# Two self-attentions of a decoder: the second fill unit of a group goes to the free accumulator half, and the next turns stand directly behind the last scores

## The chip, the cores and the metric

One Trainium2 chip, all 8 NeuronCores. Four cores share one sequence of the batch of two, and each core writes 64 rows of the result. The time is that of the slowest core for one execution, in microseconds (us) on the device. Engines are named TensorE (PE in rows; PEld is its weight load), VectorE (DVE), ScalarE (ACT), GpSimd (POOL) and SyncE (SP), which issues the transfers.

## The reference, cut to what matters

The input is x of shape 2 x 256 x 512, float32. Two decoder layers of three blocks each follow, and every block reads a layer-normalised x and adds its result to x. The two self-attentions, which the kernel calls a0 and a1, are the blocks that the change touches:

```python
# a0: 32 query heads of 16 features, 16 key/value heads
scores = jnp.einsum('bgkqd,bkld->bgkql', q, k) * SCALE
scores = jnp.where(causal, scores, jnp.float32(-jnp.inf))
w = jax.nn.softmax(scores, axis=-1)
out = jnp.einsum('bgkql,bkld->bgkqd', w, v)
...
# a1: 32 heads of 16 features, with ALiBi slopes and an output projection
scores = jnp.einsum('bqhd,bkhd->bhqk', q, k) * scale
scores = scores + alibi[None, :, None, :]
scores = jnp.where(causal[None, None, :, :], scores, jnp.float32(-1000000000.0))
attn = jax.nn.softmax(scores, axis=-1)
out = jnp.einsum('bhqk,bkhd->bqhd', attn, v).reshape(B, S, D)
return jnp.einsum('bsd,od->bso', out, w_out) + b_out
```

The other blocks are a product with the quantised context, a quantised linear layer with GELU, a cross-attention of 32 query and 8 key/value heads of 128 features over context and x, and a linear layer with routed low-rank additions.

## The kernel before

The program is written out by hand for each engine, with semaphores. Each self-attention handles its 32 heads in four groups (g = 0 to 3) of eight heads. `self_order` makes one list of steps for a whole attention, and `self_pe`, `self_act`, `self_dve` and `self_pool` each walk this same list and do their own part of each step. The place of a step in the list is therefore its place in the queue of every engine that has a part in it, and each engine takes its queue strictly in order.

The steps of a group:

- `project` (filled in four `part` steps, one for each chunk of 128 input features) makes keys, values and queries in a bank of PSUM. VectorE adds the bias and stores them (L833 in before).
- `keys` and `queries` (together "split"): ScalarE writes the high bfloat16 parts (L742, L747, L753). `low_k` and `low_q` (together "low"): VectorE writes the low parts (L841, L846 for keys, L852, L853 for queries).
- `turn_k`, `turn_q`, `turn_m`: TensorE transposes the features of keys, of queries, and of queries with the row maxima in place, eight transposes each (L596), and VectorE (L861) or, for `turn_q`, ScalarE (L758) copies the bank out.
- `max`: scores with queries on the partitions (L617, closed by the mask matmuls L529), whose maximum VectorE takes (L869). L876 and L877 write the maxima among the query features, which `turn_m` then turns. There are three of these per group, and they stand one group ahead of the exponentials.
- `exp`: scores with keys on the partitions (L637, L529), whose exponentials ScalarE takes (L765). Four per group (j = 0 to 3).
- `pv`: probabilities times values into one half of `acc` (L659), group g into half g % 2. `gather` (ScalarE, L772) copies the half out, `turn_o` transposes it (L670), VectorE divides by the sums (L884, L888; in a0 also L894). In a1 `turn_att` (L678, copy L776) and `out` (L686) follow.

While a group's scores and exponentials run, TensorE fills time with other units, two per group, two parts at each j: `project` steps of later groups, and the `value` and `key` units of the cross-attention (L927 to L929), which ScalarE and VectorE empty (L946 and L950 for values, L987 for keys). A unit's first part comes at j = 0 or j = 2, its last at j = 1 or j = 3.

PSUM has eight banks: four are the two `pair` tensors of the scores, two are the ring `TB` (rows say `turn`), two are the halves `OB` of `acc`. Every fill unit and every turn takes the next bank of the ring of two; `ring_free` makes TensorE wait until the step two places before it in the ring was emptied. The scores take the two pairs in turn (`fill_free`), and wait for the maximum or exponential two score steps earlier.

At the end of a group (j = 3) the list has: `exp`, two parts of the second unit, `pv`, in a1 `turn_att`, the low step (a1), then the turns of keys and queries of group g + 2, then `turn_m` of group g + 1, and then the scores of the next group.

## Time and profile before

| | us |
|---|---|
| runs (median 319.19) | 319.19, 317.82, 342.93 |
| the profiled execution: its time | 319.8 |
| its span, core 0, the slowest | 318.0 |
| spans of the 8 cores | 311.2 to 318.0 |
| TensorE matmul busy | 279.7 (88%) |
| VectorE busy | 181.3 (57%) |
| ScalarE busy | 164.2 (52%) |
| GpSimd busy | 98.0 (31%) |

The span runs from the first to the last instruction of a core; the run's time is 1.8 us more. In rows of a timeline the columns are start (us), busy time (us), engine, line and operation, output and inputs by the program's names, shape, count, and in brackets the idle time of the engine just before, with what ended it. A row "x16" merges sixteen instructions. A matmul row ends when its last result is written, so the following row can begin before it ends. `room` and `kv` are the two large SBUF tensors in which most operands lie.

### The profile page before, as it was taken

Reading aid. Unit: us, or ns where it says so; the run is one execution under the profiler, and the core shown is the slowest. Engines: PE = TensorE matmul, PEld = TensorE weight load, DVE = VectorE, ACT = ScalarE, POOL = GpSimd, SP = SyncE. Lnnn points to the kernel's source line nnn. Section 1 sums busy time; section 2 is a strip of 40 time slices with the busy share of each in tenths; the row PEclk is TensorE's granted clock in tenths of the full one; section 3 lists DMA queues with packets and bytes.
Section 4 is the critical chain, followed back from the end, with each engine's and each line's share of the span. In section 5 each row is a group of like instructions: output and inputs, shape, how many; then the busy total and the mean of one; then the engine's idle time right before and its main releaser. Section 6 shows DMA issues by size and latency. Waiting matters only on the chain.

```text
span 318.0 us, 6062 instructions; the slowest of 8 cores (311.2 to 318.0 us)
## 1 busy us (share of the span) xinstructions
PE 279.7 (88%) x2352; PEld 156.3 (49%) x2374; DVE 181.3 (57%) x387; ACT 164.2 (52%) x331; POOL 98.0 (31%) x152
## 2 busy tenths in 40 slices
PE   6968789898669898679999899999889999999985
PEld 2424355444324455345554445564455766666543
DVE  3563866694478785756655115356646576566222
ACT  1144265545444774454467534655856766777311
POOL 3116581442646888413002220550500000000000
PEclk9968979998998999999999999999999999999998
DMA  6774999910000000000090004560013588312000
GB/s 175 195 289 137 310 295 336 224 70 1 2 0 2 0 0 0 3 2 0 14 382 6 0 2 177 221 246 20 1 49 129 221 309 307 90 59 121 3 0 17
DMA packets 7514, 35.09 MB, mean 110 GB/s; under 512 B 1342, under 2 KB 1726, under 8 KB 4798
## 3 DMA queue, kind: packets, MB, share of 16 engines
q1 hardware_dynamic: 7486, 34.71, 32.4%
q8 instruction: 19, 0.31, 0.4%
q14 instruction: 9, 0.07, 0.1%
HBM read 34.58 MB, written 0.13 MB: 109 GB/s over the span
## 4 chain that ended last, share of the span: by engine, by line
PE 65%; DVE 12%; POOL 7%; ACT 6%; DMA 5%; issue 4%; SPq 1%; DVEq 0%; ACTq 0%; POOLq 0%
DMA kv<-in_a_w 5%; PE acc L1440 5%; PE turn L928 4%; PE turn L927 4%; PE turn L1373 4%; PE pair L529 3%; PE acc L927 3%; DVE nmax L869 3%; PE turn L929 3%; PE acc L928 3%; PE acc L929 3%; PE turn L596 3%; PE turn L1410 3%; PE turn L565 3%; PE acc L659 3%
## 5 line engine op out<-in xcount | busy, mean ns | idle before, releaser
L765 ACT ACTIVATE room<-pair 128x768 f32<-128x768 f32 x32 | 25.6, 811 | 30.7 <-PE pair L529 30.6
L710 POOL TENSOR_TENSOR LOW<-kv,HIGH 128x256 bf16<-128x256 f32 x40 | 26.3, 691 | 46.5 <-ACT HIGH L704 46.5
L869 DVE TENSOR_REDUCE nmax<-pair 128x4 f32<-128x1024 f32 (+1 forms) x24 | 29.2, 1224 | 16.5 <-PE pair L529 16.4
L1599 ACT ACTIVATE room<-pair,xnb,cq 128x768 f32<-128x768 f32 x16 | 15.9, 996 | 13.2 <-DVE xnb L1817 13.2
L728 POOL TENSOR_TENSOR room<-room 128x256 bf16<-128x256 f32 x24 | 16.1, 707 | 17.0 <-ACT room L722 17.0
L1271 POOL TENSOR_TENSOR cq<-ssq,neghalf 128x2 f32<-128x2 f32 x8 | 5.6, 701 | 51.0 <-DVE ssq L1806 51.0
L565 PE MATMUL turn<-kv,XT 128*128 128x512 f32 x32 | 18.0, 708 | 3.4 <-DMA kv<-in_a_w 3.1
L928 PE MATMUL turn<-LOW,HIGH 128*128 128x512 bf16 x48 | 18.2, 379 | 2.1 <-DVE osc L888 1.1
L1034 POOL TENSOR_SCALAR ssk<-ssk 128x4 f32<-128x4 f32 x12 | 2.8, 232 | 53.4 <-ACT room L995 52.9
L596 PE MATMUL turn<-identb,room 128*128 128x128 bf16 x176 | 14.2, 231 | 4.5 <-DVE room L833 1.3
L929 PE MATMUL turn<-HIGH,LOW 128*128 128x512 bf16 x47 | 17.8, 379 | 0.0
L1613 ACT COPY room<-turn 128x1024 bf16<-128x1024 bf16 x16 | 16.2, 1015 | 2.7 <-PE turn L1410 2.5
L1827 DVE SCALAR_TENSOR_TENSOR room<-room,xri 128x768 bf16<-128x768 f32 x16 | 16.1, 1013 | 2.8 <-ACT room L1606 2.7
L1815 DVE TENSOR_REDUCE xmx<-pair 128x1 f32<-128x768 f32 x16 | 15.2, 952 | 3.3 <-PE pair L929 3.3
L1440 PE MATMUL acc<-room 128*64 128x512 f32 x64 | 15.5, 605 | 0.6 <-ACT room L1620 0.6
L861 DVE COPY room<-turn 128x512 f32<-128x512 f32 x14 | 9.7, 689 | 11.0 <-PE turn L596 10.8
L596 PEld LDWEIGHTS turn<-identb,room 128*128 128x128 bf16 x176 | 11.3, 104 | 9.3 <-issue 3.1
L927 PE MATMUL turn<-HIGH 128*128 128x512 bf16 x41 | 15.6, 381 | 0.1
L758 ACT COPY room<-turn 128x1024 bf16<-128x1024 bf16 x8 | 8.0, 1013 | 14.3 <-PE turn L596 14.3
L1606 ACT ACTIVATE room<-room,xri 128x768 bf16<-128x768 f32 x16 | 14.9, 946 | 0.0
L617 PE MATMUL pair<-room 64*128 64x128 bf16 x192 | 9.6, 218 | 6.0 <-issue 2.8
L659 PE MATMUL acc<-room 128*32 128x256 f32 (+1 forms) x256 | 14.6, 349 | 0.1
(279 smaller groups left out, 689.6 us busy)
## 6 DMA issues: line engine op xcount, KB each, us to landing
room<-in_x_wq SPq DMA_DIRECT2D x8, 1024.0 KB, 5.7
room<-in_x_wo SPq DMA_DIRECT2D x8, 1024.0 KB, 5.4
kv<-in_wkv SPq DMA_DIRECT2D x8, 512.0 KB, 15.3
room<-in_a_w SPq DMA_DIRECT2D x4, 768.0 KB, 15.2
kv<-in_a_w SPq DMA_DIRECT2D x2, 512.0 KB, 7.6
kv<-in_a_w SPq DMA_DIRECT2D x1, 1024.0 KB, 15.8
kv<-in_ctx_t SPq DMA_DIRECT2D x2, 512.0 KB, 15.9
kv<-in_ctx_n SPq DMA_DIRECT2D x1, 1024.0 KB, 9.5
```

The lines of the kernel that those rows point to most:

```text
L565: mm = nc.tensor.matmul(TB[b][:, 0:nw * P].rearrange("p (m f) -> p m f", m=nw), XT[:, c, t * P:(t + 1) * P], W0[:, st, c, :, :], start=(c ...
L596: mm = nc.tensor.transpose(TBb[b][:, o:o + P], src[:, t, pr * 2 * EXT:(pr + 1) * 2 * EXT], identb[:])
L659: mm = nc.tensor.matmul(OB[g % 2][j * VW:(j + 1) * VW, cols + kt * P:cols + T * P], VX[:, st % 3, kt * HG + 4 * half + j, :], PE32[:, (4 * ...
L710: sub = nc.gpsimd.tensor_tensor(LOW[:, at_], STG[:, n % STAGES, o:o + STEP], HIGH[:, at_], ALU.subtract)
L728: sub = nc.gpsimd.tensor_tensor(W1P[n][:, 1, o:o + STEP], w[:, o:o + STEP], W1P[n][:, 0, o:o + STEP], ALU.subtract)
L765: nc.scalar.activation(PE32[:, q % RING], pair[f % 2][:].rearrange("p (h k) -> p h k", h=2)[:, :, 0:WID], ACT.Exp).then_inc(s.exps.sem, 1)
L869: nc.vector.tensor_reduce(dst, pair[f % 2][:].rearrange("p (e x k) -> p e x k", e=2, k=w), AX.X, ALU.max, negate=True).then_inc(s.max.sem, 1)
L927: nc.tensor.matmul(dst, high, mhigh, start=start, stop=False)
L928: nc.tensor.matmul(dst, high, mlow, start=False, stop=False)
L929: return nc.tensor.matmul(dst, low, mhigh, start=False, stop=stop)
L1440: mm = nc.tensor.matmul(OB[1][half * ROWS:(half + 1) * ROWS, :], OT[:, h % 2, o:o + ROWS], WOs[h % 3][:, 2 * half + j, :], start=(h == 0 a ...
L1613: nc.scalar.copy(PXT[:, (3 * h + i) % 6].rearrange("p k a n -> p (k a n)"), TBb[x_bank(("pt", h, i))]).then_inc(x_pta, 1)
```

## The change

Four things change in the list, and the banks with it:

- The turns of keys and queries of group g + 2 move from the end of the group to directly behind its last `exp` (j = 3).
- `turn_m` of group g + 1 moves from the start of that group to j = 3 of group g, behind the third part of the second unit. The unit's last two parts, in which a turn now stands, and `pv` come later than before.
- In a1, `split_at` goes from 2 to 1: `keys` and `queries` of group g + 2 come at j = 1, `low_k` and `low_q` at j = 2, one j earlier each. In a0 they keep their places.
- The second unit of a group (its first part comes behind `exp` 2) is filled in the half of `acc` that the group ahead used, `OB[(g + 1) % 2]`, and no longer in the ring. `acc_free` waits until that group's outputs were gathered. The first `pv` of group g + 1 waits until the unit was emptied. The ring so has one step fewer per group, which shifts the banks of the others.

```diff
-    split_at = 0 if na > 1 else 2
+    split_at = 0 if na > 1 else 1
...
     for g in range(G):
-        if g > 0:
-            order.append(("turn_m", g))
         for j in range(HG // 2):
...
             order.append(("exp", g, j))
+            if j == 3 and g + 2 < G:
+                order.extend(prepare(g + 2, "turn"))
             order.extend(fill[:1])
+            if j == 3 and g + 1 < G:
+                order.append(("turn_m", g + 1))
             if item and j % 2:
                 order.extend(fill[1:] + [item])
...
                 order.extend(prepare(g + 2, "split" if j == split_at else "low"))
             order.extend(extras.get((g, j), []))
-        if g + 2 < G:
-            order.extend(prepare(g + 2, "turn"))
...
+                self.in_acc = {}
+                for i, item in enumerate(self.order):
+                    if item[0] == "part" and item[2] == 0:
+                        at_ = [o for o in self.order[:i] if o[0] == "exp"][-1:]
+                        if at_ and at_[0][2] == 2:
+                            self.in_acc[item[1]] = at_[0][1]
+                self.ring = [i for i in filled if i not in self.in_acc]
...
+            def home(self, item):
+
+                if item in self.in_acc:
+                    return OB[(self.in_acc[item] + 1) % 2]
+                return TB[self.bank(item)][:]
+
+            def filled_ahead(self, g):
+
+                return [i for i, at_ in self.in_acc.items() if at_ == g - 1]
...
+            def acc_free(item):
+                g = s.in_acc[item]
+                if g > 0:
+                    pe.wait_ge(*s.gathered(g))
+                elif s is a1:
+                    pe.wait_ge(*kv_emptied(kv_last(3, 4)))
...
                 if kind == "part":
                     _, filled, c = item
-                    b = ring_free(filled) if c == 0 else s.bank(filled)
+                    if c == 0:
+                        (acc_free if filled in s.in_acc else ring_free)(filled)
+                    bank = s.home(filled)
...
                         if g >= 2:
                             pe.wait_ge(*s.gathered(g - 1))
+                        for ahead in s.filled_ahead(g):
+                            pe.wait_ge(*s.emptied(ahead))
```

Every other line of the diff puts `s.home(item)` or `bank` where the ring bank was named.

How the queues of the engines change is seen in the rows of instructions in program order. The line numbers of the changed kernel are higher; L596, L617, L637 and L659 of before are L623, L644, L664 and L688 in it.

First TensorE at the end of a1's group 0. Here `turn<-room,XT` are the parts of the unit `project` (3, 0), `acc<-room` is `pv`, and `pair` are scores. Before:

```order
L637 MATMUL pair<-room 128x128 x6
L529 MATMUL pair<-maskk,identb 64x2x64 x4
L927 MATMUL turn<-room,XT 128x384
L928 MATMUL turn<-room,XT 128x384
L929 MATMUL turn<-room,XT 128x384
L927 MATMUL turn<-room,XT 128x384
L928 MATMUL turn<-room,XT 128x384
L929 MATMUL turn<-room,XT 128x384
L659 MATMUL acc<-room 32x256 x4
L659 MATMUL acc<-room 32x128 x4
L596 MATMUL turn<-identb,room 128x128 x24
L617 MATMUL pair<-room 128x128 x8
```

And now:

```order
L547 MATMUL pair<-maskk,identb 64x2x64 x4
L623 MATMUL turn<-identb,room 128x128 x16
L956 MATMUL acc<-room,XT 128x384
L957 MATMUL acc<-room,XT 128x384
L958 MATMUL acc<-room,XT 128x384
L623 MATMUL turn<-identb,room 128x128 x8
L956 MATMUL acc<-room,XT 128x384
L957 MATMUL acc<-room,XT 128x384
L958 MATMUL acc<-room,XT 128x384
L688 MATMUL acc<-room 32x256 x4
L688 MATMUL acc<-room 32x128 x4
L644 MATMUL pair<-room 128x128 x8
```

Sixteen turns moved ahead of both parts and of `pv`, eight between the parts, and the unit is now written to `acc`.

Then VectorE at the end of a0's group 1. L950 empties the second unit (a value unit), L898 is a step of the context's quantisation, L861 copies `turn_m` out, and L869 is the maximum of the next scores. Before:

```order
L950 TENSOR_TENSOR kv<-turn,kv 128x512
L898 TENSOR_SCALAR kv<-kv 128x2048
L861 COPY room<-turn 128x512
L869 TENSOR_REDUCE nmax<-pair 128x2x4
L908 TENSOR_REDUCE wab<-kv 128x1
```

And now, where L890 is that copy, L979 empties the unit, L927 is the quantisation and L898 the maximum:

```order
L890 COPY room<-turn 128x512
L979 TENSOR_TENSOR kv<-acc,kv 128x512
L927 TENSOR_SCALAR kv<-kv 128x2048
L898 TENSOR_REDUCE nmax<-pair 128x2x4
L937 TENSOR_REDUCE wab<-kv 128x1
```

The copy moved from behind the emptying and the quantisation to ahead of them.

Last VectorE at the end of a1's group 0, from the split of the row maxima (L876, L877) to the copies of the turns (L861). L833 stores the second unit, L841 to L853 write the low parts. Before:

```order
L876 CAST room<-nmax 128x16
L877 TENSOR_TENSOR room<-nmax,room 128x16
L833 TENSOR_TENSOR room<-turn,room 128x3x128
L841 TENSOR_SCALAR room<-albb 128x16x3
L846 TENSOR_TENSOR room<-room 128x16x16
L852 MEMSET room 128x16x2
L853 SCALAR_TENSOR_TENSOR room<-room 128x16x16
L861 COPY room<-turn 128x512 x2
```

And now, the same operations under their new lines:

```order
L905 CAST room<-nmax 128x16
L906 TENSOR_TENSOR room<-nmax,room 128x16
L870 TENSOR_SCALAR room<-albb 128x16x3
L875 TENSOR_TENSOR room<-room 128x16x16
L881 MEMSET room 128x16x2
L882 SCALAR_TENSOR_TENSOR room<-room 128x16x16
L890 COPY room<-turn 128x512 x2
L862 TENSOR_TENSOR room<-acc,room 128x3x128
```

The storing of the unit moved from ahead of the low parts to behind the copies of the turns.

## Rows read from the trace of the kernel before

**Rows 1.** The head of the page: the span and its core.
```profile
span 318.0 us, 6062 instructions; the slowest of 8 cores (311.2 to 318.0 us)
```

**Rows 2.** The page's chain that ended last, share of span by engine.
```profile
PE 65%; DVE 12%; POOL 7%; ACT 6%; DMA 5%; issue 4%; SPq 1%; DVEq 0%; ACTq 0%; POOLq 0%
```

**Rows 3.** Timeline of TensorE, core 0, a0: starts, busy, idle before.
```profile
46.73 0.40 PE L617 MATMUL pair<-room 64*128 64x128 bf16 x8 [0.28 <-issue]
...
58.83 1.07 PE L596 MATMUL turn<-identb,room 128*128 128x128 bf16 x16 [0.61 <-DVE kv L950]
60.60 0.40 PE L617 MATMUL pair<-room 64*128 64x128 bf16 x8 [0.70 <-issue]
...
67.71 0.38 PE L700 MATMUL turn<-wab,ones 128*128 128x1 f32 x2 [0.25 <-DVE kv L950]
...
74.30 0.62 PE L596 MATMUL turn<-identb,room 128*128 128x128 bf16 x8 [0.62 <-DVE kv L950]
75.71 0.34 PE L637 MATMUL pair<-room 64*128 64x128 bf16 x6 [0.79 <-DVE room L861]
...
83.96 0.63 PE L670 MATMUL turn<-ident,room 128*128 128x128 f32 x4 [1.60 <-ACT room L772]
```

**Rows 4.** Timeline of TensorE, core 1, from a0's third end to its last turns.
```profile
69.86 0.34 PE L637 MATMUL pair<-room 64*128 64x128 bf16 x6 [0.79 <-DVE room L861]
...
77.10 0.63 PE L670 MATMUL turn<-ident,room 128*128 128x128 f32 x4 [1.60 <-ACT room L772]
```

**Rows 5.** Timeline of VectorE, core 0, a0's second end.
```profile
58.08 0.69 DVE L950 TENSOR_TENSOR kv<-turn,kv 128x512 bf16<-128x512 f32 x1 [1.68 <-ACT kv L946]
58.69 1.22 DVE L898 TENSOR_SCALAR kv<-kv 128x2048 f32<-128x2048 f32 x1
59.94 0.69 DVE L861 COPY room<-turn 128x512 f32<-128x512 f32 x1
61.38 1.23 DVE L869 TENSOR_REDUCE nmax<-pair 128x8 f32<-128x1024 f32 x1 [0.75 <-PE pair L529]
```

**Rows 6.** Timeline of TensorE, core 0, a1's three group ends.
```profile
147.81 0.34 PE L927 MATMUL turn<-room,XT 128*128 128x384 bf16 x1
...
150.44 1.15 PE L596 MATMUL turn<-identb,room 128*128 128x128 bf16 x16 [0.69 <-DVE room L846]
...
152.74 0.40 PE L617 MATMUL pair<-room 64*128 64x128 bf16 x8 [0.28 <-issue]
...
158.75 0.30 PE L529 MATMUL pair<-maskk,identb 64*64 64x128 bf16 x4
...
161.33 0.39 PE L927 MATMUL turn<-HIGH 128*128 128x512 bf16 x1
...
163.79 1.25 PE L596 MATMUL turn<-identb,room 128*128 128x128 bf16 x16
...
166.18 0.40 PE L617 MATMUL pair<-room 64*128 64x128 bf16 x8 [0.38 <-issue]
...
177.87 0.61 PE L596 MATMUL turn<-identb,room 128*128 128x128 bf16 x8
179.27 0.34 PE L637 MATMUL pair<-room 64*128 64x128 bf16 x6 [0.79 <-DVE room L861]
```

**Rows 7.** Timeline of VectorE, core 0, a1's first and second end.
```profile
147.33 0.23 DVE L877 TENSOR_TENSOR room<-nmax,room 128x16 bf16<-128x16 f32 x1
149.10 0.56 DVE L833 TENSOR_TENSOR room<-turn,room 128x384 f32<-128x384 f32 x1 [1.53 <-PE turn L929]
...
149.87 0.42 DVE L846 TENSOR_TENSOR room<-room 128x256 bf16<-128x256 f32 x1
...
161.21 0.42 DVE L846 TENSOR_TENSOR room<-room 128x256 bf16<-128x256 f32 x1
```

**Rows 8.** Timeline of ScalarE, core 0: the gather in a1's second group.
```profile
158.06 0.58 ACT L772 COPY room<-acc 128x512 f32<-128x512 f32 x1 [1.08 <-PE acc L659]
```

**Rows 9.** Windows, core 0: us, TensorE busy (count), granted clock, DMA share, GB/s.
```profile
77.00:78.00 1.00, 1.00 (x17) 0.50 0.02 8
147.00:194.00 47.00, 43.13 (x486) 1.00 0.18 69
```

More of the change, by code:

```diff
@@ L464, in __init__ @@
                 kinds = ("turn_k", "turn_q", "turn_m", "turn_o", "turn_att", "colsum", "weight_sum")
-                self.ring = [i[1] if i[0] == "part" else i for i in self.order
-                             if i[0] in kinds or (i[0] == "part" and i[2] == 0)]
+                filled = [i[1] if i[0] == "part" else i for i in self.order
+                          if i[0] in kinds or (i[0] == "part" and i[2] == 0)]
+                self.in_acc = {}
[5 more added lines that the diff above has]
+                self.ring = [i for i in filled if i not in self.in_acc]
                 self.fills = [i for i in self.order if i[0] in ("max", "exp")]
@@ L564, in self_pe @@
                                 pe.wait_ge(s.w_rest, 16)
-                            mm = nc.tensor.matmul(TB[b][:, 0:nw * P].rearrange("p (m f) -> p m f", m=nw),
+                            mm = nc.tensor.matmul(bank[:, 0:nw * P].rearrange("p (m f) -> p m f", m=nw),
                                                   XT[:, c, t * P:(t + 1) * P], W0[:, st, c, :, :], start=(c == 0),
@@ L572, in self_pe @@
                             w = W1P[st].rearrange("p a (c f) -> p a c f", c=C)
-                            mm = split_product(TB[b][:, 0:nw * P], XTH[:, c, t * P:(t + 1) * P],
+                            mm = split_product(bank[:, 0:nw * P], XTH[:, c, t * P:(t + 1) * P],
                                                XTL[:, c, t * P:(t + 1) * P], w[:, 0, c], w[:, 1, c], c == 0, c == C - 1)
@@ L577, in self_pe @@
                         pe.wait_ge(piece_low, 6)
-                        mm = project_chunk(TB[b][:], 1, *CTX_V[filled[1]], c)
+                        mm = project_chunk(bank, 1, *CTX_V[filled[1]], c)
                     else:
-                        mm = project_chunk(TB[b][:], 0, *CTX_K[filled[1]], c)
+                        mm = project_chunk(bank, 0, *CTX_K[filled[1]], c)
                     if c == C - 1:
@@ L787, in self_act @@
                     act.wait_ge(*a0.proj(G // a0.na * T))
-                    value_high(TB[s.bank(item)][:], *CTX_V[n]).then_inc(cv_high, 1)
+                    value_high(s.home(item), *CTX_V[n]).then_inc(cv_high, 1)
                 elif kind == "key":
                     act.wait_ge(*s.low(s.low_at(("low_q", G - 1))))
-                    key_copy(act, ("proj_k", item[1]), TB[s.bank(item)][:])
+                    key_copy(act, ("proj_k", item[1]), s.home(item))
                 elif kind == "key_norm":
@@ L833, in self_dve @@
                     nc.vector.tensor_tensor(NAT[:, st % 2, 0:nw, t * P:(t + 1) * P],
-                                            TB[s.bank(item)][:, 0:nw * P].rearrange("p (m f) -> p m f", m=nw),
+                                            s.home(item)[:, 0:nw * P].rearrange("p (m f) -> p m f", m=nw),
                                             row.rearrange("p (m f) -> p m f", m=nw), ALU.add).then_inc(s.nat.sem, 1)
@@ L921, in self_dve @@
                     dve.wait_ge(cv_high, VALUES.index(n) + 1)
-                    value_low(TB[s.bank(item)][:], *CTX_V[n]).then_inc(cv_low, 1)
+                    value_low(s.home(item), *CTX_V[n]).then_inc(cv_low, 1)
         def split_product(dst, high, low, mhigh, mlow, start, stop):
```

## The prediction

> **What bounds the kernel now.** I began with the page: its head gives a span of 318.0 us on the slowest core [rows 1], and the chain that ended last is 65% TensorE, 12% VectorE and 6% ScalarE [rows 2]. So this is a TensorE program that stops at certain places, and a stop is worth its length only if nothing else arrives late. The change touches the two self-attentions alone, a0 (about 20 to 85 us) and a1 (about 125 to 193 us). In TensorE's timeline of both, the long stops all lie at the same place: the end of a group of heads, where the features of the next groups are turned. The six ends are three in a0 [rows 3] and three in a1 [rows 6].
>
> The reader should see three kinds of wait there. Before the turns of a0's second and third group TensorE waits 0.61 and 0.62 us for the VectorE operation (L950) that empties a fill unit's bank. Behind the turns it waits for the copies of what it has turned (0.70 "issue", 0.79 for L861). And in a1's first end it waits 0.69 us for L846, which writes the low parts of the keys; that is no wait for a bank.
>
> A stop's real length is more than the printed idle. Sixteen turns take 1.07 us and eight take 0.62 [rows 3], so eight more cost 0.45, sixteen 0.9 and twenty-four 1.35; the time from the first turn to the next scores beyond that is lost:
> - a0, first end: 0.28 printed [rows 3].
> - a0, second: 0.61, and 60.60 - 58.83 - 0.9 = 0.87; together 1.5.
> - a0, third: 0.62, and 75.71 - 74.30 - 0.45 = 0.96; together 1.6.
> - a1, first: 0.69, and 152.74 - 150.44 - 1.35 = 0.95; together 1.64 [rows 6].
> - a1, second: 166.18 - 163.79 - 1.35 = 1.04.
> - a1, third: 179.27 - 177.87 - 0.45 = 0.95.
>
> In all 7.0 us. The change adds no matmul, copy or transfer; all it can move is this sum.
>
> **The change, part by part.** (1) The next turns now stand directly behind the last scores, ahead of two parts of the fill unit and ahead of the probabilities times values (pv). Two parts take 1.1 us in a1's first group, and the pv run 0.8 (my estimate from the gap of 2.63 between 147.81 and 150.44 less the wait of 0.69 and the parts) [rows 6]. That is about as long as a copy by ScalarE with its start, so behind the turns nothing is left to wait for. (2) turn_m comes between the two parts, one part behind turn_k, so the copy of turn_k out of the same bank has passed. (3) The second unit accumulates in the free half of acc, so the turns need no bank from it, and the waits for L950 go.
>
> *a0, first end.* No unit is filled there; only pv moves behind the turns. It covers the 0.28: **0.3**.
>
> *a0, second end.* TensorE gets all 1.5 back, but VectorE does not. Its order there is L950 (58.08), L898 (58.69), L861, and the maximum L869 of the third-next scores at 61.38 [rows 5]. In the new order L861 goes first, into time in which VectorE idled. But the unit's last part now stands behind sixteen turns, 0.9 later, less the 0.3 won before, so L950 begins at 58.7 and L898 at 59.3. L898 occupies VectorE 1.25 (58.69 to 59.94), and L869 begins at 60.55, not 61.38. From there VectorE is full up to L950 of the next unit, and TensorE still waits for that at 67.71 [rows 3]. So 0.83 in all, of which **0.55** is new; the other 1.0 of TensorE's gain turns into a wait of scores for L869 before 63.
>
> *a0, third end.* No maximum follows, so the whole **1.6** comes back. The next thing after it are exps, pv and turns in a chain that runs to the end of a0; the late pieces' split on ScalarE and GpSimd and the normalisation on VectorE hang on that same chain, so they come earlier with it.
>
> *a1, first end.* TensorE reaches the place of the turns at 147.81 [rows 6]. Low keys are no longer queued behind the emptying of the projection: VectorE was idle from 147.56 to 149.10 [rows 7]. In the new order it can start at 147.56; I allow 0.3 for the small operation ahead of L846, and from the start of L846 to the first turn the trace has 0.57 (149.87 to 150.44). So turn_k starts at 148.43: a new stop of 0.62. The queries' part is written right behind and, by my estimate, holds turn_q another 0.1. Returned: 1.64 - 0.7 = **0.95**. The high parts of keys and queries move ahead of an exp on ScalarE and delay it by about 0.9; its result is first needed at the next group's scores, over 3 us later, so I cost it at nothing.
>
> *a1, second end.* Low keys keep their place, behind the maximum and the normalising of the outputs. L846 starts at 161.21 [rows 7], so turn_k may start at 161.78, but TensorE is there at 161.33 [rows 6]: 0.45 of new stop, and the queries' part again some 0.1. Returned: 1.04 - 0.55 = **0.5**.
>
> *a1, third end.* Nothing but turn_m, whose input is long ready: **0.95**.
>
> *The new wait.* The first part of an accumulator unit waits until the other group's outputs were gathered. Queued behind it on TensorE are the whole unit, the next scores and turns. In a1's second group the gather runs from 158.06 to 158.64 [rows 8], and the scores ahead of the first part run until 159.05 [rows 6], so it is covered by 0.4; where the cover goes, each such place costs what the gather is late. I take nothing. pv's new wait for an emptied unit is a whole group old when it is asked.
>
> Sum: 0.3 + 0.55 + 1.6 + 0.95 + 0.5 + 0.95 = 4.85, taken as **4.9 us**. The profiled run took 319.8, 1.8 more than its span; the median shown is 319.19. I start from 319.5, between them, and come to **314.6 us**.
>
> A rule speaks for more than this sum. What the rows show is that only two of the six stops are waits for a bank (L950), and that one is a wait for low keys [rows 3, 6]. The Trainium skill, page "Perfetto Trace Analysis", section "Optimization Strategy", says that the same gap repeating on the engine that should be full can mean that buffers in SBUF or PSUM are too few. If that held for all six, the third bank would give all 7.0 back: 312.5. By that rule the trace agrees for two of the six.
>
> **The rivals.**
> *All 7.0 returned (312.5).* For it: VectorE idles in a1, so low keys might come early enough. Against: L846 in a1's second end keeps its place, and VectorE is full behind L869 in a0. Chance 0.08.
>
> *The clock stays up at the end of a0 (313.6).* From the scores behind the third end to the last turns core 0 takes 83.96 - 75.71 = 8.25 us [rows 3], core 1 77.10 - 69.86 = 7.24 [rows 4]. Core 0 was granted 0.50 there, 1.2 GHz, in 77 to 78 [rows 9], after the two stops of 0.62 and 0.79. With these gone it might stay at 2.4 GHz: 1.0 more. Against: core 1 had the same two stops and kept its clock. Chance 0.10.
>
> *Low keys come no earlier in a1 (316.6).* If L846 is ready at 150.44 as before, the first end has 2.63 of stop at its front in place of 1.64 behind: 1.0 lost, not 0.95 won; total 2.9. Against: VectorE's idle stretch. Chance 0.08.
>
> *Nothing moves (319.5).* Another engine or a transfer ends last behind each attention. Against: no transfer runs late in a0, and the chain there is TensorE's own. Chance 0.03.
>
> *Slower (320.4).* Where the turns wait for low keys, TensorE stops with two parts and pv queued behind it, and its clock could fall in a1, which it does not now (1.00 from 147 to 194) [rows 9]. One such fall costs 1.0 in some 8 us (8.25 against 7.24) [rows 3, 4]. Over the 47 us from 147 to the end of a1 that is 5.9, which takes back 4.9 and 1.0 more; it decides from about 40 us of such a clock. Against it: the new stops are shorter than those removed. Chance 0.05. The Trainium skill, page "TensorE: Matmul & The Clock Gate", section "A second HAM failure mode: psum-queue depth-cycling", tells of such a swing where TensorE idles briefly between groups that go through the banks; a third bank adds to such cycling. In a0 the row of 0.50 agrees in direction.
>
> **How the numbers follow.** The sum as worked out has the other 0.66, and its own range is 313.3 to 316.0: every term may miss by 0.3, and cores differ in where their clock is low. 312.4 to 317.3 takes in the other cases but the last two. 2%, about what a measurement of this kernel can tell from no change, is 6.4 us, below 313.1. All of the first rival and part of the second lie there: faster 0.12. Slower by over 2% needs more than the slow case gives: 0.02. Within 2%: 0.86.
>
> **What would show it.** In a0's third end and a1's third end no idle of TensorE before or behind the turns. In a0's second, L869 starting about 1.2 behind L898, and a new wait of scores for it of about half a microsecond. In a1's first and second end a stop of 0.4 to 0.7 before the turns put down to L846's line, and none behind. Time from the first turn of a0's second end to the first scores of the next group under 3 us. I am wrong if those stops exceed 1 us, if the first part of a unit in acc waits for the gather, or if the span from the first scores of a1 to its last output shortens by less than 1.5 us.

## The result and the profile after

The changed kernel takes 313.56 us (median of 4 runs, 313.08 to 314.12), the kernel before 319.41 (median of 4: 319.19, 317.82, 342.93, 319.64); their ratio is 0.9843, with a 95% interval of 0.9808 to 0.9878. So it is faster, by less than 2%. In some executions of the kernels here several cores run at a mean granted clock of 0.91 or less throughout, where the others have 0.95 or more, and take 10 us and more longer (by its length the one of 342.93 us is such a one); the ratio leaves such executions out, and spans and sections below are those of the other, undisturbed cores. The profiled execution took 314.12 us; the rows below are from its page and its core 1. Code that the diff pushed down has new line numbers: L596 of before is L623, L617 is L644, L637 is L664, L846 is L875, L861 is L890, L869 is L898, L898 is L927, L950 is L979, L772 is L801.

The head of the page, its row of TensorE, and the chain that ended last (these answer to [rows 1, 2]):

```profile
span 312.3 us, 6089 instructions; the slowest of 8 cores (307.0 to 312.3 us)
...
PE 283.9 (91%) x2374; PEld 157.1 (50%) x2374; DVE 182.5 (58%) x387; ACT 164.6 (53%) x331; POOL 97.8 (31%) x152
...
PE 69%; DVE 15%; ACT 4%; DMA 4%; issue 3%; POOL 2%; SPq 1%; DVEq 0%; ACTq 0%; POOLq 0%
```

TensorE is now 91% busy and holds 69% of the chain (65% before). Its timeline in the first self-attention, with the ends that [rows 3] show for the kernel before:

```profile
40.39 2.72 PE L623 MATMUL turn<-identb,room 128*128 128x128 bf16 x24
43.04 0.86 PE L688 MATMUL acc<-room 128*32 128x256 f32 x16
43.83 0.40 PE L644 MATMUL pair<-room 64*128 64x128 bf16 x8
...
53.05 0.62 PE L623 MATMUL turn<-identb,room 128*128 128x128 bf16 x8
...
56.13 0.40 PE L644 MATMUL pair<-room 64*128 64x128 bf16 x8
...
59.08 0.40 PE L644 MATMUL pair<-room 64*128 64x128 bf16 x8 [0.31 <-DVE nmax L898]
...
64.14 0.38 PE L729 MATMUL turn<-wab,ones 128*128 128x1 f32 x2 [0.61 <-DVE kv L979]
...
68.51 0.61 PE L623 MATMUL turn<-identb,room 128*128 128x128 bf16 x8
...
70.49 0.34 PE L664 MATMUL pair<-room 64*128 64x128 bf16 x6
...
77.73 0.63 PE L699 MATMUL turn<-ident,room 128*128 128x128 f32 x4 [1.60 <-ACT room L801]
```

All three ends are clean: turns, the last parts (not shown), pv (L688) and the next scores follow without a bracket. What is new are two waits inside the group behind the second end, 0.31 and 0.61 us. VectorE's timeline says why:

```profile
56.07 0.69 DVE L979 TENSOR_TENSOR kv<-acc,kv 128x512 bf16<-128x512 f32 x1 [0.57 <-ACT kv L975]
56.68 1.22 DVE L927 TENSOR_SCALAR kv<-kv 128x2048 f32<-128x2048 f32 x1
57.81 1.22 DVE L898 TENSOR_REDUCE nmax<-pair 128x8 f32<-128x1024 f32 x1
58.94 2.28 DVE L937 TENSOR_REDUCE wab<-kv 128x1 f32<-128x2048 f32 x1
61.14 1.22 DVE L930 TENSOR_SCALAR room<-kv 128x2048 bf16<-128x2048 f32 x1
62.27 1.22 DVE L898 TENSOR_REDUCE nmax<-pair 128x4 f32<-128x1024 f32 x1
63.40 0.68 DVE L979 TENSOR_TENSOR kv<-turn,kv 128x512 bf16<-128x512 f32 x1
```

It has no idle time from 56.07 to 64.1 us. The maximum L898, for which the scores at 59.08 wait, stands behind L927; L979, for which L729 waits, stands behind L937 and L930.

In the second self-attention (compare [rows 6]) the first and second end have a stop ahead of the turns and none behind; the third has none:

```profile
143.72 1.15 PE L623 MATMUL turn<-identb,room 128*128 128x128 bf16 x16 [0.44 <-DVE room L875]
...
147.00 0.40 PE L644 MATMUL pair<-room 64*128 64x128 bf16 x8
...
153.25 0.39 PE L956 MATMUL acc<-HIGH 128*128 128x512 bf16 x1
...
156.04 1.15 PE L623 MATMUL turn<-identb,room 128*128 128x128 bf16 x16 [0.39 <-DVE room L875]
...
169.90 0.61 PE L623 MATMUL turn<-identb,room 128*128 128x128 bf16 x8
...
172.25 0.34 PE L664 MATMUL pair<-room 64*128 64x128 bf16 x6
```

The gather of the outputs by ScalarE, on which the accumulator unit's first part (153.25) has its new wait, was over by 152.91:

```profile
152.32 0.59 ACT L801 COPY room<-acc 128x512 f32<-128x512 f32 x1 [1.08 <-PE acc L688]
```

### The profile page after: what moved, and what is told of

The parts are those of the page before. It is cut to its first block, busy times and chain, and to the rows that moved or that the text cites. A ratio compares the mean times of both kernels' runs of the same rounds, so it can differ in the third digit from the quotient of the medians.

```text
span 312.3 us, 6089 instructions; the slowest of 8 cores (307.0 to 312.3 us)
## 1 busy us (share of the span) xinstructions
PE 283.9 (91%) x2374; PEld 157.1 (50%) x2374; DVE 182.5 (58%) x387; ACT 164.6 (53%) x331; POOL 97.8 (31%) x152
## 4 chain that ended last, share of the span: by engine, by line
PE 69%; DVE 15%; ACT 4%; DMA 4%; issue 3%; POOL 2%; SPq 1%; DVEq 0%; ACTq 0%; POOLq 0%
PE acc L956 5%; PE acc L1469 5%; PE acc L957 5%; PE acc L958 5%; DVE nmax L898 4%; DMA qs<-in_m_scales 4%; PE turn L956 4%; PE turn L1402 4%; PE turn L958 3%; PE turn L957 3%; PE turn L623 3%; PE turn L1439 3%; PE pair L547 3%; PE acc L688 3%; PE pair L715 2%
## 5 line engine op out<-in xcount | busy, mean ns | idle before, releaser
L898 DVE TENSOR_REDUCE nmax<-pair 128x4 f32<-128x1024 f32 (+1 forms) x24 | 29.2, 1223 | 18.7 <-PE pair L547 18.6
L1642 ACT COPY room<-turn 128x1024 bf16<-128x1024 bf16 x16 | 16.2, 1016 | 2.7 <-PE turn L1439 2.5
L623 PE MATMUL turn<-identb,room 128*128 128x128 bf16 x176 | 14.4, 234 | 2.5 <-DVE room L862 1.3
L623 PEld LDWEIGHTS turn<-identb,room 128*128 128x128 bf16 x176 | 11.8, 105 | 7.4 <-issue 3.7
L1439 PE MATMUL turn<-identb,room 128*128 128x128 bf16 x192 | 14.4, 219 | 0.2 <-DVE room L1863 0.2
L1024 ACT ACTIVATE room<-room 128x128 f32<-128x128 f32 x48 | 14.2, 298 | 0.2
L644 PE MATMUL pair<-room 64*128 64x128 bf16 x192 | 9.7, 220 | 4.7 <-ACT room L787 1.8
L890 DVE COPY room<-turn 128x512 f32<-128x512 f32 x14 | 9.6, 689 | 7.2 <-PE turn L623 7.0
L688 PE MATMUL acc<-room 128*32 128x256 f32 (+1 forms) x256 | 13.7, 332 | 0.1
L1439 PEld LDWEIGHTS turn<-identb,room 128*128 128x128 bf16 x192 | 12.0, 98 | 3.3 <-ACT room L1642 1.9
L956 PE MATMUL acc<-room,kv 128*128 128x256 bf16 x48 | 13.1, 273 | 0.0
```

The lines of the kernel that those rows point to most:

```text
L623: mm = nc.tensor.transpose(TBb[b][:, o:o + P], src[:, t, pr * 2 * EXT:(pr + 1) * 2 * EXT], identb[:])
L688: mm = nc.tensor.matmul(OB[g % 2][j * VW:(j + 1) * VW, cols + kt * P:cols + T * P], VX[:, st % 3, kt * HG + 4 * half + j, :], PE32[:, (4 * ...
L898: nc.vector.tensor_reduce(dst, pair[f % 2][:].rearrange("p (e x k) -> p e x k", e=2, k=w), AX.X, ALU.max, negate=True).then_inc(s.max.sem, 1)
L956: nc.tensor.matmul(dst, high, mhigh, start=start, stop=False)
L1439: mm = nc.tensor.transpose(TBb[b][:, o:o + P], src[:, h % 2, j, (2 * i + kk) * P:(2 * i + kk + 1) * P], identb[:])
L1642: nc.scalar.copy(PXT[:, (3 * h + i) % 6].rearrange("p k a n -> p (k a n)"), TBb[x_bank(("pt", h, i))]).then_inc(x_pta, 1)
```

## A yardstick for the experiments

The experiments are compared by sections of TensorE's timeline, not by totals. Totals decide little here: the shortest execution of e1 took 315.49 us where 317.0 was expected, that of e3 317.86 where 316.2 was. A section runs from a group's first scores to the next group's and holds the end named over it. The last of each self-attention begins 0.33 us later, at the mask matmuls that close those first scores, and runs to the start of the last turn of outputs: in the rows above from 56.46 (L547, behind the scores at 56.13) to 77.73, 21.27 us. Where the clock is full, each comes out the same within about 0.02 us on the cores of a run; e8's first column is the exception (12.60, but 12.41 and 12.54 on two cores). In us:

```
                      a0 2nd end  a0 3rd end | a1 1st   a1 2nd   a1 3rd |  sum
before                  13.87       22.02    | 11.97    13.44    22.09  | 83.39
after                   12.31       21.27    | 10.83    13.02    21.23  | 78.66
e1  a0 only             12.30       21.27    | 11.97    13.45    22.09  | 81.08
e2  accumulator only    13.27       21.33    | 11.97    13.44    22.09  | 82.10
e3  order only          13.88       22.29    | 10.88    13.89    22.13  | 83.07
e4  e3 in a1, all in a0 12.31       21.27    | 10.88    13.89    22.13  | 80.48
e6  L937 earlier        12.30       20.23    | 10.83    13.02    21.23  | 77.61
e8  turn_m late         12.60       22.27    | 10.93    13.20    22.28  | 81.28
e9  low parts ahead     12.31       21.27    | 10.36    13.02    21.24  | 78.20
e11 ... of outputs, too 12.31       21.27    | 10.36    12.48    21.24  | 77.66
e12 e6, e11, L927 later 12.31       19.97    | 10.36    12.48    21.24  | 76.36
e13 e3, ring exchanged  13.88       22.29    | 10.88    13.04    21.28  | 81.37
```

## Experiments: which part of the change does it

**One self-attention alone.** The second keeps the order and the banks of before.

```diff
-    split_at = 0 if na > 1 else 1
+    split_at = 0 if na > 1 else 2
...
-            if j == 3 and g + 2 < G:
+            if not (na == 1) and j == 3 and g + 2 < G:
...
-                        if at_ and at_[0][2] == 2:
+                        if na > 1 and at_ and at_[0][2] == 2:
```

> a0 as in the changed kernel, a1 as before. Theory: the six ends add up, and a0's three give 0.3 + 0.6 + 1.6 = 2.5 of the whole, which the rest of the program does not swallow: about 317.0 us (ratio 0.992), and a1's ends show 0.69, 0.38 and 0.79 of idle as before. Rival: GpSimd and VectorE behind a0 end last, and a0's gain is lost there: 319.4 (1.000). Other rival: nearly all of the gain is a0's: 314.5.

Measured: the first self-attention's sections are those of the changed kernel, the second's those of before, to 0.01 us. The two gains (2.31 us, and 2.42 for the rest of the way to the changed kernel) add up and don't touch each other.

**The accumulator alone**, in the order of before.

```diff
-    split_at = 0 if na > 1 else 1
+    split_at = 0 if na > 1 else 2
...
+        if g > 0:
+            order.append(("turn_m", g))
...
-            if j == 3 and g + 2 < G:
-                order.extend(prepare(g + 2, "turn"))
...
-            if j == 3 and g + 1 < G:
-                order.append(("turn_m", g + 1))
...
+        if g + 2 < G:
+            order.extend(prepare(g + 2, "turn"))
```

> The second units go to acc, the order of the list stays as before. Theory: only the waits for L950 ahead of the turns are the bank's. VectorE's queue then gates: in a0's second end the maximum follows the copy of turn_m at 60.6 instead of 61.4 (0.75), in the third the copy of turn_m stands behind the emptying and exp comes 0.7 earlier; a1 gives nothing. Total 1.4: 318.0 us (0.9955). Rival, too few banks cause all six stops: all 7.0 come back, 312.4 (0.978). Second rival, the bank is worth nothing by itself: 319.4.

Measured: 0.60 and 0.69 us in the first self-attention, nothing in the second; 0.75 and 0.7 had been expected. Only the waits for the bank went. So of the change's 4.73 us in these sections a third bank by itself is worth 1.29.

**The order alone**, everything in the two turn banks. It is not quite the order of the change: the turns stand behind both last parts of the unit, not ahead of them and between them.

```diff
-            if j == 3 and g + 2 < G:
-                order.extend(prepare(g + 2, "turn"))
...
-            if j == 3 and g + 1 < G:
-                order.append(("turn_m", g + 1))
...
+            if j == 3:
+                order.extend((prepare(g + 2, "turn") if g + 2 < G else []) + ([("turn_m", g + 1)] if g + 1 < G else []))
...
-                        if at_ and at_[0][2] == 2:
+                        if False and at_ and at_[0][2] == 2:
```

> The ring as before, no unit in acc; at a group's end the turns stand behind both parts of the unit and ahead of pv (they can't stand between the parts, whose bank is of the ring). Theory: pv covers the copies, but in a0 the turns still wait 0.6 for L950's operation, so a0 gives 0.3 + 0.1 + 0; in a1 the parts stand ahead of the turns and cover the low keys, so the stops before turn_k vanish and turn_q waits some 0.4 for the unit's emptying: 1.3 + 0.6 + 0.95 = 2.85. Total 3.2: 316.2 us (0.990). Rival, the free bank is what makes the new order work: under 1.0, 318.5 or more.

Measured: 1.09 us won in the second self-attention's first end, but 0.45 lost in its second and nothing won in its third. In the first self-attention nothing was won in the second end, and 0.27 lost in the third. In sum 0.32 us are left of the change's 4.73, where 3.2 had been expected: the expectation missed, and the rival (under 1.0) has the size. TensorE's timeline in the second self-attention, core 4:

```profile
158.78 1.07 PE L621 MATMUL turn<-identb,room 128*128 128x128 bf16 x16 [0.72 <-ACT room L1014]
160.19 0.62 PE L621 MATMUL turn<-identb,room 128*128 128x128 bf16 x8 [0.34 <-DVE room L888]
...
173.31 0.62 PE L621 MATMUL turn<-identb,room 128*128 128x128 bf16 x8 [0.72 <-ACT room L1014]
```

L1014 is ScalarE's copy of the fill unit out of its bank. The turn directly behind the unit wants that bank.

**The order alone in the second self-attention, the whole change in the first.**

```diff
-            if j == 3 and g + 2 < G:
+            if na > 1 and j == 3 and g + 2 < G:
...
-            if j == 3 and g + 1 < G:
+            if na > 1 and j == 3 and g + 1 < G:
...
+            if na == 1 and j == 3:
+                order.extend((prepare(g + 2, "turn") if g + 2 < G else []) + ([("turn_m", g + 1)] if g + 1 < G else []))
...
-                        if at_ and at_[0][2] == 2:
+                        if na > 1 and at_ and at_[0][2] == 2:
```

> a0 as in the changed kernel; a1 with the ring and the turns behind both parts and ahead of pv. Theory: a0's 2.5 plus a1's 2.85 = 5.3, some 0.4 more than the changed kernel: 314.1 us against 319.4, ratio 0.983. a1's first end shows no wait for low keys, but one of some 0.4 for L833's operation before turn_q. Rival: in a1 the accumulator bank carries the gain, and this is 1 us or more behind the changed kernel: 315.5 or more (0.988).

Measured: 1.8 us behind the changed kernel, as the rival had it. That seemed to say that the accumulator carries the gain in the second self-attention. But the two turn banks are given out in alternation, and moving the turns had also changed which bank a turn gets. The next run tells the two apart.

**The order alone with one exchange**: in the second self-attention the turn of outputs comes ahead of the last fill unit. The edit of the order alone, and:

```diff
+            turn_first = na == 1 and j == 2 and 4 * g + j - LAG >= 4 and (4 * g + j - LAG) % 4 == 0
+            if turn_first:
+                order.append(("turn_o", (4 * g + j - LAG) // 4 - 1))
             order.extend(fill[:1])
...
-            if q >= 4 and q % 4 == 0:
+            if q >= 4 and q % 4 == 0 and not turn_first:
```

> The kernel with the order alone (the turns directly behind the unit, everything in the two turn banks, nothing in the accumulator), with one place exchanged in the second self-attention: the turn of outputs stands ahead of the group's last fill unit instead of behind its first part, so that the turn behind the unit alternates onto the outputs' bank and not onto the unit's own. My theory (what that kernel lost in the second and third end is the turn waiting for the bank of the unit right ahead of it, which ScalarE empties behind an exp: 0.72 us at 158.78 and at 173.31 on core 4): the third end gets back 0.7 us, 22.13 becomes 21.3 to 21.5 us, and the second end 0.4 to 0.7 us, 13.89 becomes 13.2 to 13.5 us, where the turn of queries still waits 0.2 us for that bank. Rival (two banks are too few for that order whatever the turn of it, and only the accumulator brings the gain): the stop moves to another turn and both sections stay within 0.2 us.

Measured: 13.89 became 13.04 and 22.13 became 21.28 us. TensorE, core 4, has these turns now:

```profile
154.87 0.61 PE L624 MATMUL turn<-identb,room 128*128 128x128 bf16 x8
155.76 1.13 PE L624 MATMUL turn<-identb,room 128*128 128x128 bf16 x16 [0.28 <-ACT room L1017]
...
168.55 0.61 PE L624 MATMUL turn<-identb,room 128*128 128x128 bf16 x8
```

With no unit in the accumulator this kernel has 45.20 us in the three sections where the changed kernel has 45.08 and the kernel before 47.50. In the second self-attention, then, turns ahead of pv and the earlier splits give 2.3 of 2.4 us without the accumulator, which only saves them from the wrong alternation. How much of the first end's gain is the earlier splits' no run tells. In the first self-attention, where nothing was exchanged, the same alternation stands against the order alone; on core 1 of this run a turn waits for the unit (L980), for 1.40 us in the second end and as long in the third:

```profile
52.14 1.07 PE L624 MATMUL turn<-identb,room 128*128 128x128 bf16 x16 [1.40 <-DVE kv L980]
```

Whether an exchange there would replace the accumulator too was not tried.

**turn_m late**: the last turn at the start of the next group, as before the change.

```diff
     for g in range(G):
+        if g > 0:
+            order.append(("turn_m", g))
...
-            if j == 3 and g + 1 < G:
-                order.append(("turn_m", g + 1))
```

> The changed kernel, but the turn of the third kind (that of the queries with the maxima, 8 matmuls, line 623) stands at the start of the next group again, as before the change; the unit in the accumulator and the earlier turns of keys and queries stay. My theory: its copy on VectorE (0.69 us, with a handover on both sides 1.3 us) is hidden behind the last outputs and the first scores where there are such, so the first and second ends of each self-attention lose 0 to 0.4 us, and at the third ends, where no turn of queries follows and only one turn is left, the 0.75 us (first) and 0.86 us (second) that the change brought are lost again: 21.27 to 22.0 us, and 21.23 to 22.1 us; in all 1.6 to 2.4 us longer. Rival (the gain of the third ends comes from the bank, not from that turn's place): 21.3 and 21.2 stay within 0.2 us. Second rival: every end needs it, then each of the six loses 0.6 us or more, 3.6 us in all.

Measured: 1.00 and 1.05 us lost in the two third ends, 0.29, 0.10 and 0.18 in the others, 2.6 in all, a little more than expected. The wait for the copy is back where only one turn is left, for instance in the second self-attention (core 1):

```profile
172.56 0.61 PE L623 MATMUL turn<-identb,room 128*128 128x128 bf16 x8
173.96 0.34 PE L664 MATMUL pair<-room 64*128 64x128 bf16 x6 [0.79 <-DVE room L890]
```

## Experiments: what the change left

**The sum of absolute weights a group earlier.**

```diff
-    (1, 3): [("quantise_ctx", 1), ("split", 6)], (2, 0): [("weight_abs",), ("quantise_ctx", 2)],
+    (1, 3): [("quantise_ctx", 1), ("split", 6)], (1, 0): [("weight_abs",)], (2, 0): [("quantise_ctx", 2)],
```

> The changed kernel with one thing more: VectorE's sum of absolute weights (line 937, 2.28 us on core 1 at 58.94) stands in group 1 behind its first exp instead of ahead of group 2's, a stretch in which VectorE has gaps of 1.24 and 1.29 us. My theory (the piece of the change that TensorE did not get back in the first self-attention is VectorE's queue, full from 56.07 to 64.1 us): the idle times of 0.31 us behind line 898 at 59.08 and of 0.61 us behind line 979 at 64.14 go, and the third group of the first self-attention gets about 0.9 us shorter (21.27 us from its first scores to its last turn of outputs become 20.3 to 20.5; 12.31 us of the group ahead stay, or grow by up to 0.3 if the copy of line 890 is late). Rival (those idle times only stand for the same wait elsewhere, for instance ScalarE or the DMA of weights): the two sections keep 12.31 and 21.27 within 0.2 us. The second self-attention stays 10.65, 10.83, 13.02, 21.23.

Measured: 21.27 became 20.23 us, 1.04 less. The wait of 0.61 is gone; that of 0.31 for L898 stayed (I had expected it to go too), since L927, ahead of that maximum, had not moved. Core 1:

```profile
57.06 0.40 PE L644 MATMUL pair<-room 64*128 64x128 bf16 x8 [0.31 <-DVE nmax L898]
```

**Low parts ahead of the split of the maxima**, in the second self-attention. `split_max` is a new function that holds the two operations of that split (L905 and L906 of the changed kernel).

```diff
-                    if r == 2:
+                    if r == 2 and not (na == 1 and 0 < g < G - 1):
+                        split_max(g)
...
+                    if na == 1 and 1 < g:
+                        split_max(g - 1)
```

> The changed kernel with two short VectorE operations (lines 905 and 906, the maxima cut in two halves) placed behind the low parts of the next keys and queries (lines 870 to 882) in the second self-attention's first and second ends, instead of ahead of them; same work. My theory (the new stops of 0.44 us at 143.72 and 0.39 us at 156.04, which the prediction priced at 0.7, are this queue of VectorE): both stops go, as the low keys are then ready at about 143.1 and 155.4 us, and the turn that needs the maxima, 1.4 us behind, does not wait for them: 10.83 becomes 10.35 to 10.5 us and 13.02 becomes 12.6 to 12.75 us, about 0.8 us in all. Rival: the turns only wait one place later, for the maxima or for the copy (line 890), and both sections stay within 0.15 us. The first self-attention stays 12.31 and 21.27 us.

Measured: the first end's stop is gone (10.36 us, 0.47 less); the second's is not, against the expectation. VectorE, core 1, in the second end:

```profile
147.00 1.22 DVE L909 TENSOR_REDUCE nmax<-pair 128x4 f32<-128x1024 f32 x1 [0.79 <-PE pair L547]
148.69 0.26 DVE L918 RECIPROCAL rinv<-turn 128x16 f32<-128x16 f32 x1 [0.47 <-PE turn L699]
148.98 0.42 DVE L922 TENSOR_TENSOR room<-turn,rinv 128x256 f32<-128x256 f32 x1
149.32 0.20 DVE L879 TENSOR_SCALAR room<-albb 128x48 bf16<-128x48 bf16 x1
149.62 0.42 DVE L884 TENSOR_TENSOR room<-room 128x256 bf16<-128x256 f32 x1
```

The split had only filled a gap of 0.47 in which VectorE waits for the turn of outputs; L918 and L922 still stand ahead of the low keys (L884).

**Low parts ahead of those two as well.** A new step `msplit` calls `split_max`.

```diff
+            if na == 1 and g + 2 < G and j == 2:
+                order.extend(prepare(g + 2, "low"))
...
+            if na == 1 and g + 2 < G and j == 2:
+                order.append(("msplit", g + 1))
```

> As the run before with the low parts ahead, but in the second self-attention the low parts of the next keys and queries now stand directly behind the last maxima on VectorE, ahead of the outputs' two operations (0.26 and 0.42 us) too, and the maxima are cut in two behind those. My theory: the 0.39 us stop that stayed in the second end (in the run before, the turn at 150.19 still waited for the low keys, which had come to stand behind those two operations) is the same queue: now it goes, and 13.02 us become 12.6 to 12.75 us; the first end keeps its 10.36 us. Rival: the turn of the queries, 0.5 us behind, then waits for the bank that the outputs' operation empties, and the section stays within 0.15 us of 13.02 us. The third ends and the first self-attention stay as they are.

Measured: 12.48 us, 0.54 less, somewhat more than expected, and no bracket ahead of the turns or behind them (core 1):

```profile
150.92 1.07 PE L629 MATMUL turn<-identb,room 128*128 128x128 bf16 x16
```

**Both gains together, and L927 behind the maximum; and the changed kernel on the same chip.** The edit of the run before, and:

```diff
-    (1, 3): [("quantise_ctx", 1), ("split", 6)], (2, 0): [("weight_abs",), ("quantise_ctx", 2)],
+    (1, 3): [("split", 6)], (1, 0): [("weight_abs",)], (2, 0): [("quantise_ctx", 1), ("quantise_ctx", 2)],
```

> The changed kernel with the three VectorE reorderings together: the sum of absolute weights a group earlier (measured: 1.04 us), the low parts ahead of the other short operations in the second self-attention (0.47 us in the first end, 0.35 us expected in the second), and line 927 (1.22 us) behind the first maxima of group 2 of the first self-attention instead of ahead of them (expected: the 0.31 us wait for line 898 goes, 20.23 becomes 19.9 to 20.0 us). My theory (these waits are VectorE's queue and nothing else bounds those stretches): sections of 12.31 and 19.95, and 10.36, 12.65 and 21.23 us, together 2.1 to 2.3 us under the changed kernel, so near 311.3 us where that has 313.56. Rival: one gap closed opens another or the clock of TensorE falls for the fewer idle times, and less than 1 us is left.

> The changed kernel itself, for a comparison on one chip: 12.31 and 21.27, 10.83, 13.02 and 21.23 us in the sections, 1.6% under the kernel before.

Measured: at full clock every section as expected or, in the second end of the second self-attention, shorter (12.48 us), in sum 2.30 us under the changed kernel. Its two shortest executions took 311.6 and 312.92 us, where 311.3 had been expected. But the spans of the undisturbed cores fell by less: 307.18 us (mean of 50) against 308.24 (mean of 40; kernel before 313.67, 64), and the mean clock of those cores is 0.971 against 0.981. That is 1.06 us, nearly what the rival said. The rest was lost at the start of the second self-attention. Windows of core 2, first of this kernel, then of the changed kernel on the same chip:

```profile
120.00:140.00 20.00, 15.56 (x147) 8.45 (x146) 10.43 (x20) 8.71 (x11) 7.52 (x12) 0.77 0.01 2
```

```profile
120.00:140.00 20.00, 15.62 (x189) 8.95 (x188) 13.24 (x23) 12.20 (x16) 7.61 (x12) 1.00 0.01 2
```

The same busy time holds 147 matmuls, not 189: the granted clock is 0.77, a mix of the full and the half level. The section ahead of the first end takes 10.65 us at full clock; in this run it takes 11.9 us on four and 11.4 on the other two undisturbed cores. The first end's takes 12.6 or 12.7 instead of 10.36 on those four, and 10.36 on those two. The sum of absolute weights alone a group earlier has the first of these, too (11.5 to 12.4 us on five of its eight cores), but its spans still fell by what its section gave: 307.12 us, a mean of 16 cores on another chip. What the clock goes by here stays open.

**The low parts alone, timed.**

> The changed kernel with only the reordering of the short VectorE operations in the second self-attention (the low parts of the next keys and queries directly behind the last maxima), timed. Sections as measured before: 12.31, 21.27, 10.36, 12.48, 21.24 us. My theory: as nothing else moves and the clock of TensorE does not fall for it, its cores' spans lie 1.0 us under those of the changed kernel (308.24 us, a mean over cores), at 307.2 us. Rival: as in the run with all three reorderings, the clock takes half of it or more back, 307.7 us or above.

Measured: a mean span of 307.33 us (40 cores) with a clock of 0.978, 0.9 us under the changed kernel's 308.24 and, with two reorderings fewer, nearly as good as the run of all. So each gain kept about its size alone, and of the 2.30 us together less than half stayed. Where all its cores were undisturbed it took 312.65 and 311.98 us, the changed kernel 313.49 and 311.76: totals do not separate them. Both are ahead of the kernel before (315.52 to 319.55 us).

## Why the prediction was right, and where a term was off

The prediction said 314.6 us; 313.56 was measured. By its terms, at full clock:

- *First self-attention.* First end 0.3: the bracket of 0.28 is gone (row 43.83). The clock changes level in that group, so its section has no one length: 11.16 us before as a mean of the eight cores, 10.42 and 10.73 in the two profiles of the changed kernel, 0.4 to 0.7 less. Second end 0.55, third 1.6: measured 1.56 and 0.75. The sum is 2.31, against 2.15. The mechanism (TensorE is free, VectorE is not) was right. The prediction books VectorE's price of 1.0 to the second end, though by its own words the wait comes behind it ("before 63"); laid out by sections it says 1.5 and 0.6 to 0.65, which is close. The section of the second end has its whole stop back, and VectorE's debt shows behind it, as 0.31 at 59.08, the wait for the maximum put at half a microsecond, and 0.61 at 64.14, where 0.25 had been [rows 3]. The run with L937 moved took back 1.04 us: the cap of VectorE was real, and larger than any single bracket. L898 began 1.13 us behind L927, near the 1.25 worked out. From the first turn to the next scores it took 3.08 us, not under 3.
- *Second self-attention.* 0.95, 0.5 and 0.95 predicted; 1.14, 0.42 and 0.86 measured, 2.42 against 2.40. The stops ahead of the turns are 0.44 and 0.39 us by L875, where 0.7 and 0.55 were allowed. The brackets alone are too short a price: with these waits taken away the sections got 0.47 and 0.54 us shorter, so the second was allowed rightly and the first 0.2 too high. (In the second end the sixteen turns take 1.15 us, and 1.07 once the wait is gone.)
- *The waits costed at nothing.* The gather ended 0.34 us ahead of the part that waits for it, close to the 0.4 worked out. The delayed exp cost nothing that shows in a section.
- *What the prediction gave no thought to* is that the order alone would change the alternation of the two banks. As the change puts the unit elsewhere, this did not touch the sum, but it is what the accumulator is for in the second self-attention. Saying that the waits for a bank are two of six was right for the kernel before (1.29 us measured) and incomplete for the new order.

The rivals. All 7.0 returned: no, 4.7 in the five sections, with the low keys and VectorE as the two limits named. The rule of the Trainium skill's page "Perfetto Trace Analysis", section "Optimization Strategy", that the same gap repeating can mean too few buffers, holds for 1.29 us of it. The clock at the end of the first self-attention: five of eight cores had 23.0 us there before, 1.0 more than at full clock; all eight have 21.27 after. Core 1's window is

```profile
70.00:78.00 8.00, 5.90 (x111) 3.40 (x104) 2.93 (x5) 6.28 (x9) 1.76 (x3) 1.00 0.01 3
```

But four of the eight cores then needed 48.1 us for what lies between the self-attentions, where one did before (48.2; 45.9 to 46.5 on the others), and a fifth had a lowered clock at the start of the second self-attention (11.68 and 12.03 us for the sections that take 10.65 and 10.83; granted clock 0.78 from 124 to 136 us on core 0). As a mean of the eight cores, the stretch from the first scores of the last group to those of the second self-attention got 0.8 us shorter, and 0.75 of that is the order's. So that rival's 1.0 us came and was lost again behind it. Sections give 4.7, with the first end's 0.3 5.0, which is the 1.57% of the ratio. The medians differ by 5.85, and the mean span of the undisturbed cores on one chip by 5.43 (313.67 to 308.24 us). What lies beyond 5.0 is within the first end's 0.4 to 0.7 and the scatter between runs; no run assigns it. Slower by the clock: it did not fall with the new stops on core 1, whose granted clock is 1.00 from 143 to 185 us, and core 0's low stretch began ahead of them. Nor did the third bank lower the clock over the program: on one chip the mean of the undisturbed cores is 0.981 against 0.977 for the kernel before. (That rival's own sum is 320.5, not 320.4.)

## What to carry to other kernels

When a pair of buffers used in turn serves several kinds of work, moving one kind also changes who gets which buffer; before adding a buffer, exchange two neighbours in the cycle and see whether the wait goes. A gain on one engine is worth what its partner's queue allows, so read the partner's timeline for a stretch without idle time and look there for an operation that may stand anywhere else. Put the producer of what the main engine wants next directly behind the last thing it wanted, ahead of work that is due later, even where that work is short.

## What I had not expected of the hardware

Sections of several microseconds repeat to 0.02 us across cores and chips (21.27, 13.02, 21.23), so changes of a tenth can be read from one profile while totals scatter by 2. And removing 2.30 us of waits lowered the spans by 1.06 us only. All six undisturbed cores of the profiled execution had a lowered clock at the start of the second self-attention, where no core of the changed kernel's profile on that chip had it, with the order on TensorE unchanged throughout. Core by core it is not settled by the kernel: in the changed kernel's first profile one of eight cores has it, and so has one with the low parts alone. It is not only a matter of fewer waits: the kernel with the late turn_m, which waits 2.6 us more, had 11.7 to 11.9 us for the section of 10.65 on six of eight cores, and 13.2 or 13.3 us for the next on four of them.
